# FP4 weights: rounding them in their own layout and turning the values, instead of turning ratios and scales apart

### What is the reference?

```python
def fp4_quant_dequant(x):          # blocks of 16 along the last dim
    xb = x.reshape(shape[:-1] + (shape[-1] // 16, 16))
    scale = jnp.maximum(jnp.max(jnp.abs(xb), axis=-1, keepdims=True) / 6.0, 1e-12)
    idx = jnp.searchsorted(_MID, jnp.abs(xb / scale))
    return (_GRID[idx] * jnp.sign(xb / scale) * scale).reshape(shape)   # grid 0 .5 1 1.5 2 3 4 6

def fp4_linear(x, w):
    return jnp.einsum('bsk,nk->bsn', fp4_quant_dequant(x), fp4_quant_dequant(w))

xn = _layernorm(x)
q, k = gelu(xn @ Wq.T + bq) + 0.21, gelu(xn @ Wk.T + bk) + 0.21     # 16 heads of 8
v = xn @ Wv.T + bv
z = 1.0 / (einsum('bhnd,bhd->bhn', qh, kh.mean(axis=2)) + 1e-06)
kv = einsum('bhnd,bhne->bhde', rope(k) * n**-0.5, v * n**-0.5)
res = einsum('bhnd,bhde->bhne', rope(q), kv) * z + xn
x = x + layernorm(res) * gamma + beta
h = silu(fp4_linear(_layernorm(x), w_gate)) * fp4_linear(_layernorm(x), w_up)   # 128 -> 352
x = x + fp4_linear(h, w_down)                                       # 352 -> 128
```

### What does the change do?

The ratio and its square become the moving operand of the rounding products, 384 columns at once, with the scaled identity as the stationary one; the rounded weight is no longer turned by them. VectorE multiplies it by the block scales, read straight from the array of block scales with each repeated 16 times, into w_value. TensorE then turns w_value and ScalarE copies it to w_t. The widened scales, w_wide, and their turned copy, w_scale_t, are gone. All engines have new orders of calls. The declarations of buffers and semaphores, which change with this, are left out.

```diff
...
@@ -444,9 +442,10 @@
 
             def weight_values(a):
                 dve.wait_ge(w_grid_product, a + 1)
-                dve.wait_ge(w_scale_t_done, a + 1)
-                nc.vector.scalar_tensor_tensor(out=w_t[:, a], in0=grid_lane[w_lane[a]][:, 0:HIDDEN_PAD], scalar=-FLOOR,
-                                               in1=w_scale_t[:, a], op0=ALU.add, op1=ALU.mult).then_inc(w_t_done, 1)
+                nc.vector.scalar_tensor_tensor(out=w_value[:, a].rearrange("p (b k) -> p b k", k=FP4_BLOCK),
+                                               in0=grid_lane[w_lane[a]][:, 0:HIDDEN_PAD].rearrange("p (b k) -> p b k", k=FP4_BLOCK),
+                                               scalar=-FLOOR, in1=spread_blocks(w_scale[:, a], W_BLOCKS),
+                                               op0=ALU.add, op1=ALU.mult).then_inc(w_value_done[a], 1)
 
             def centred_pair(j):
                 return guarded(x1_c[:, j, 1:1 + PAIR * X_GUARDED])
@@ -518,40 +517,40 @@
             rope_keys(0)
             weight_amax(GATE)
             weight_amax(UP)
+            rope_keys(1)
             key_heads()
-            rope_keys(1)
             weight_amax(DOWN)
-            invert_denominators(0)
-            weight_scales()
-            mask_heads()
-            widen_z(0)
-            invert_denominators(1)
             place_eps(0)
             place_eps(1)
+            weight_scales()
+            invert_denominators(0)
             place_eps(2)
+            invert_denominators(1)
+            widen_z(0)
             widen_z(1)
+            mask_heads()
             queries_over_den(0)
+            queries_over_den(1)
             even_queries(0)
             odd_queries(0)
-            queries_over_den(1)
+            odd_queries(1)
+            place_eps(3)
             even_queries(1)
-            place_eps(3)
-            odd_queries(1)
+            weight_values(GATE)
             times_gamma(0)
             times_gamma(1)
-            weight_values(GATE)
+            weight_values(UP)
             add_attention(0)
             add_attention(1)
             times_gamma(2)
             x1_amax(0)
             times_gamma(3)
             x1_ratio(0)
-            weight_values(UP)
             add_attention(2)
             add_attention(3)
+            weight_values(DOWN)
             x1_values(0)
             x1_amax(1)
-            weight_values(DOWN)
             x1_ratio(1)
             hidden(0)
             hidden_amax(0)
@@ -674,26 +673,26 @@
                 nc.gpsimd.memset(h_square[:, :, HIDDEN:], 0.0).then_inc(pads_set, 1)
 
             set_pads()
+            make_identity()
             set_power()
-            make_identity()
             make_head_mask()
             make_centring()
             in_rstds(0)
             in_rstds(1)
             turn_keys(0)
             turn_keys(1)
+            add_beta()
             weight_below()
             weight_ratio(GATE)
             weight_ratio(UP)
             weight_ratio(DOWN)
-            add_beta()
             res_rstds(0)
             res_rstds(1)
             widen_x1(0)
-            x1_means()
             x1_rstds(0)
             widen_x1(1)
             x1_rstds(1)
+            x1_means()
             widen_hidden(0)
             hidden_below(0)
             pool_hidden_ratio(0, 1)
@@ -731,11 +730,6 @@
                 act.wait_ge(rope_loaded, 16)
                 nc.scalar.mul(rope[:, :, 2 * COUPLES:], rope[:, :, 0:COUPLES], -1.0).then_inc(rope_done, 1)
 
-            def widen_weight(a):
-                act.wait_ge(w_scale_done, 1)
-                nc.scalar.copy(w_wide[:, a].rearrange("p (b k) -> p b k", k=FP4_BLOCK),
-                               spread_blocks(w_scale[:, a], W_BLOCKS)).then_inc(w_wide_done, 1)
-
             def lifts():
                 act.wait_ge(identity_done, 1)
                 nc.scalar.mul(plus_lift[:, :], identity[:, :], LIFT)
@@ -750,9 +744,9 @@
                 act.wait_ge(kv_c_product, 1)
                 nc.scalar.copy(flat(kv_c[:, :, :]), kv_bank[:, P:3 * P]).then_inc(kv_c_done, 1)
 
-            def weight_scale_t(a):
-                act.wait_ge(w_scale_turned, a + 1)
-                nc.scalar.copy(w_scale_t[:, a], scale_lane[w_lane[a]][:, 0:HIDDEN_PAD]).then_inc(w_scale_t_done, 1)
+            def keep_weight(a):
+                act.wait_ge(w_turned, a + 1)
+                nc.scalar.copy(w_t[:, a], scale_lane[w_lane[a]][:, 0:HIDDEN_PAD]).then_inc(w_t_done, 1)
 
             def res_variance(t):
                 act.wait_ge(res_product, t + 1)
@@ -844,48 +838,45 @@
             start_loads()
             load_gelu()
             lifts()
-            place_biases(0)
             centre_input(0)
             centre_input(1)
+            place_biases(0)
+            place_biases(1)
             centre_input(2)
-            place_biases(1)
             keep_xn(0)
+            negative_sines()
+            keys(0)
             keep_xn(1)
-            negative_sines()
             centre_input(3)
-            keys(0)
+            values(0)
+            queries(0)
             keys(1)
-            queries(0)
-            values(0)
             values(1)
             mean_of_beta()
+            centre_beta()
             queries(1)
-            centre_beta()
             load_silu()
-            widen_weight(GATE)
-            widen_weight(UP)
+            weight_square(GATE)
             keep_kv()
-            weight_square(GATE)
-            widen_weight(DOWN)
             weight_square(UP)
-            weight_scale_t(GATE)
+            weight_square(DOWN)
             res_variance(0)
             res_variance(1)
             centre_gamma(0)
             centre_gamma(1)
             res_variance(2)
             res_variance(3)
-            weight_square(DOWN)
+            x1_variance(0)
             centre_gamma(2)
-            x1_variance(0)
-            weight_scale_t(UP)
+            keep_weight(GATE)
+            keep_weight(UP)
             centre_gamma(3)
             x1_square(0)
             x1_scale_t(0)
-            weight_scale_t(DOWN)
             x1_variance(1)
             x1_variance(2)
             x1_variance(3)
+            keep_weight(DOWN)
             silu_of(0)
             x1_square(1)
             x1_scale_t(1)
@@ -894,17 +885,17 @@
             place_x1(0)
             hidden_square(0)
             silu_of(3)
+            place_x1(1)
             hidden_scale_t(0)
             hidden_square(1)
-            hidden_scale_t(1)
-            place_x1(1)
             place_x1(2)
             place_x1(3)
+            hidden_scale_t(1)
             hidden_square(2)
+            hidden_scale_t(2)
+            hidden_square(3)
+            hidden_scale_t(3)
             outputs(0)
-            hidden_square(3)
-            hidden_scale_t(2)
-            hidden_scale_t(3)
             outputs(1)
             outputs(2)
             outputs(3)
@@ -1029,34 +1020,40 @@
                     last = nc.tensor.transpose(to[:, at:at + P], wide[:, at:at + P], identity[:, :])
                 return last
 
-            def weight_scale_turn(a):
-                pe.wait_ge(w_wide_done, a + 1)
+            def turn_weight(a):
+                pe.wait_ge(w_value_done[a], 1)
                 if a == GATE:
                     pe.wait_ge(kv_c_done, 1)
                 elif a == UP:
                     pe.wait_ge(q_even_done, PAIRS)
                     pe.wait_ge(q_odd_done, PAIRS)
                 else:
-                    pe.wait_ge(w_scale_t_done, 1)
-                turned_scales(scale_lane[w_lane[a]], w_wide[:, a], HIDDEN_PAD).then_inc(w_scale_turned, 1)
+                    pe.wait_ge(w_t_done, 1)
+                for at in range(0, HIDDEN_PAD, P):
+                    last = nc.tensor.transpose(scale_lane[w_lane[a]][:, at:at + P], w_value[:, a, at:at + P], identity[:, :])
+                last.then_inc(w_turned, 1)
 
             def weight_floor(a):
                 if a == DOWN:
-                    pe.wait_ge(w_t_done, 1)
+                    pe.wait_ge(w_value_done[GATE], 1)
                 floored(grid_lane[w_lane[a]], HIDDEN_PAD)
 
             def weight_grid(a):
                 pe.wait_ge(lifts_done, 1)
                 pe.wait_ge(w_square_done, a + 1)
-                rounded(grid_lane[w_lane[a]], HIDDEN_PAD, w_square[:, a], w_ratio[:, a]).then_inc(w_grid_product, 1)
+                to = grid_lane[w_lane[a]][:, 0:HIDDEN_PAD]
+                nc.tensor.matmul(to, plus_lift[:, :], w_square[:, a], start=False, stop=False, skip_group_check=True)
+                nc.tensor.matmul(to, off_tie[:, :], cut(w_ratio[:, a]), start=False, stop=False, skip_group_check=True)
+                nc.tensor.matmul(to, minus_lift[:, :], w_square[:, a], start=False, stop=True, skip_group_check=True
+                                 ).then_inc(w_grid_product, 1)
 
             def x1_scale_turn(j):
                 pe.wait_ge(x_wide_done, j + 1)
-                pe.wait_ge(w_scale_t_done, j + 2)
```

(57 more changed lines are left out.)

### What did one profiled run look like?

One profiled execution on the slowest core, in us unless ns is written; L12 is line 12 of the kernel. 1 busy time (PEld: TensorE's weight loads), 2 busy tenths in 40 slices (PEclk: granted clock), 3 DMA queues, 4 the chain that ended last, 5 costly groups with the idle time before them and its releaser, 6 DMA issues.

```text
span 37.4 us, 833 instructions; the slowest of 8 cores (36.7 to 37.4 us)
## 1 busy us (share of the span) xinstructions
PE 32.6 (87%) x238; PEld 24.6 (66%) x238; DVE 25.7 (69%) x85; ACT 26.5 (71%) x79; POOL 18.3 (49%) x47
## 2 busy tenths in 40 slices
PE   1999996999999999999990799999999999999500
PEld 1333363588778698789970697665668996999300
DVE  0700897400899989999999979798998999390000
ACT  0695099539897996996799995972487999923400
POOL 3968077000071649997729509807879791000000
PEclk9999999999999999999999999999999999999999
DMA  0079685999870000000000000000000000200231
GB/s 0 0 157 306 108 116 136 287 292 268 279 294 22 0 0 0 0 0 0 9 18 0 9 0 0 0 0 0 0 0 0 0 0 18 65 6 0 70 111 30
DMA packets 2548, 2.43 MB, mean 65 GB/s; under 512 B 240, under 2 KB 2416, under 8 KB 2544
## 3 DMA queue, kind: packets, MB, share of 16 engines
q1 hardware_dynamic: 2400, 2.25, 23.0%
q10 hardware_dynamic: 144, 0.13, 1.0%
HBM read 2.11 MB, written 0.26 MB: 64 GB/s over the span
## 4 chain that ended last, share of the span: by engine, by line
PE 67%; DVE 9%; DMA 8%; ACT 6%; issue 3%; DVEq 0%
DMA x_in<-in_x 8%; PE bank L1111 7%; PE bank L1029 7%; PE bank L1073 7%; PE bank L1083 6%; PE bank L939 5%; PE bank L1020 4%; PE bank L966 3%; PE bank L1023 3%; PE bank L1021 3%; PE bank L1014 3%; PE bank L1005 3%; PE bank L930 3%; PE bank L950 3%; DVE stats L337 2%
## 5 line engine op out<-in xcount | busy, mean ns | idle before, releaser
L915 PE MATMUL bank<-const-bfloat16-1.0 128*128 128x512 bf16 x13 | 5.5, 579 | 0.8 <-PEq L1238 0.8
L915 PEld LDWEIGHTS bank<-const-bfloat16-1.0 128*128 128x128 bf16 x13 | 1.8, 142 | 3.3 <-issue 3.3
L628 POOL TENSOR_TENSOR k_turned<-k_rope 128x256 f32<-128x256 f32 x2 | 1.5, 726 | 5.0 <-DVE k_rope L367 5.0
L801 ACT ACTIVATE silu<-bank,x_rstd 128x352 f32<-128x352 f32 x4 | 2.2, 550 | 1.8 <-PE bank L1073 1.8
L367 DVE SCALAR_TENSOR_TENSOR k_rope<-k,rope 128x256 f32<-128x256 f32 x4 | 1.5, 419 | 2.5 <-ACT k L719 2.5
L1073 PE MATMUL bank<-w_t,xq_t 128*128 128x352 f32 x8 | 3.1, 472 | 0.0
L1111 PE MATMUL bank<-w_t,hq_t 128*128 128x128 f32 x24 | 3.1, 279 | 0.0
L1083 PE MATMUL bank<-w_t,xq_t 128*128 128x352 f32 x8 | 3.1, 466 | 0.0
L1111 PEld LDWEIGHTS bank<-w_t,hq_t 128*128 128x128 f32 x24 | 2.8, 192 | 0.0
L1014 PE MATMUL bank<-floor_row,const-bfloat16-1.0 128*128 128x384 bf16 (+1 forms) x9 | 2.8, 315 | 0.0
L504 DVE SCALAR_TENSOR_TENSOR hq_t<-bank,h_scale_t 128x384 f32<-128x384 f32 x4 | 2.2, 554 | 0.7 <-ACT h_scale_t L810 0.6
(11 more groups left out here) (136 smaller groups left out, 106.8 us busy)
## 6 DMA issues: line engine op xcount, KB each, us to landing
w_ffn<-in_w_ffn SPq DMA_DIRECT2D x3, 192.0 KB, 5.7
q_tables<-in_q_tables SPq DMA_DIRECT2D x1, 512.0 KB, 6.6
rope<-in_rope SPq DMA_DIRECT2D x1, 256.0 KB, 5.8
out<-y SPq DMA_DIRECT2D x4, 64.0 KB, 1.6
x_in<-in_x ACTq DMA_DIRECT2D x1, 128.0 KB, 3.2
x_in<-in_x SPq DMA_DIRECT2D x1, 128.0 KB, 3.0
bias_rows<-in_bias_rows SPq DMA_DIRECT2D x1, 128.0 KB, 3.4
w_kv<-in_w_kv SPq DMA_DIRECT2D x1, 128.0 KB, 4.1
```

The lines of the kernel that those rows point to most:

```text
L915: return nc.tensor.matmul(to[:, :], nc.const_aps.tensor(1.0, [P, P], BF16), nc.const_aps.tensor(1.0, [P, 512], BF16), start=True, stop=True)
```

### How long did it take before?

| what | value |
|---|---|
| time before, median of 3 | 39.31 us (39.25 to 39.33) |
| the profiled execution's own time | 39.21 us |
| its span, slowest core | 37.4 us (cores 36.7 to 37.4) |
| TensorE busy (PE) | 32.6 us, 87% |
| ScalarE busy (ACT) | 26.5 us, 71% |
| VectorE busy (DVE) | 25.7 us, 69% |
| GpSimd busy (POOL) | 18.3 us, 49% |
| share of TensorE in the chain that ended last | 67% |
| granted TensorE clock | full in all 40 slices |

### What happened to the run time?

New time over old: 1.036, so slower.

| | before | changed |
|---|---|---|
| time, median | 39.32 us (39.06 to 39.73, 6 runs) | 40.72 us (40.57 to 41.42, 6 runs) |
| profiled execution, its slowest span | 39.21 us, 37.4 us | 40.77 us, 38.9 us |
| ratio | | 1.036, 95% interval 1.031 to 1.041 |
| TensorE / ScalarE / VectorE / GpSimd busy | 32.6 / 26.5 / 25.7 / 18.3 us | 34.6 / 25.4 / 25.8 / 18.4 us |

The account below looks back on a forecast made before the run. TensorE, busy 87% of the span, was taken to set the end, given when the first gate product can start. From 39.31 us, -0.11 (floor) - 0.1 (third hidden square) = -0.2 gave 39.1 us, range 38.5 to 39.8.

Parts of the forecast that it names:

- What bounds the kernel: TensorE, almost without a gap: Whole kernel: TensorE, busy 87% of the span and almost gapless from the first gate product on, sets the end.
- The second projection starts about 1 us later: Early part: second xn copy stands behind rope table (8.45) and first keys on ScalarE, delaying the second projection about 1 us.
- this is absorbed: Ahead of attention: block scales, done by VectorE before the denominators, absorb most of the delay; attention's products start about as before.
- strongest way to be slower: Late second xn copy not absorbed, denominators, attention and all behind 0.5 us later: 39.6 us; chance of slower overall 0.34.
- Widening taken off ScalarE ends no wait on the chain: ScalarE: three widenings, 0.91 + 0.50 = 1.41 us, are removed, but none of them ends a wait on the chain.
- three wide products cost what nine narrow ones did: TensorE's weight rounding: three wide products stream the same columns as nine narrow ones, so TensorE gains nothing.
- the turn and copy behind the values do not delay the first gate product: Weight path: turn and ScalarE copy after the values lengthen the path to weights, ready early, not that of the activations.
- The first x values, taken as unchanged: VectorE: DOWN values, about 0.56, now precede the first x values, whose end at 22.43 is taken as unchanged.
- 0.2 us gained behind the first gate product: TensorE's later stages: floor product moved ahead and earlier third hidden square together, -0.11 - 0.1 = -0.2 us.
- The floor moved ahead: TensorE: one floor product moves ahead of the first gate product, taking 0.11 us off what follows.
- the wait of 0.13 for the third hidden square: Behind the gate products: the third hidden tile's square comes earlier, taking away most of a 0.13 us wait.

### Why was the prediction wrong?

It said 39.1 us, faster by 0.2; the changed kernel takes 40.72 us against 39.32. The main cause is TensorE's clock: the new orders of the early part leave TensorE, ahead of about 13 us, with key sums and denominators of 1 to 32 columns and few wide products, and in some cores of every execution the granted clock then falls from full to half (2.4 to 1.2 GHz), mostly for 3.4 us. Such cores span 38.3 to 39.3 us, the others 36.6 to 38.0, and the slowest core is the time. That it is the narrowness of these products that lets the clock fall is the likely reading; it was not isolated.

What shows it: with three unread 512-column products added in that stretch the changed kernel kept its clock and took 39.63 us against 41.01 without them, side by side. With only the new orders of TensorE, ScalarE and VectorE up to the denominators, and the weights handled as before, the kernel took 42.59 us against 39.24, with 3 to 5 cores below full clock in each of four executions, against 2 of 13 executions with any such core; some 2.5 us of that is the clock, the rest shows on cores at full clock too. The new handling of the weights is thus not what costs most of the time: with the clock held, the changed kernel is 0.2 to 0.4 us longer than the kernel before.

Point by point:

- *What bounds the kernel: TensorE, almost without a gap; durations by the rows of the kernel before.* The step that failed. The prediction took every TensorE duration as given and never asked whether the new orders would keep the clock that these rows were measured at. The page before shows full clock in all 40 slices, the page after half clock in three and part of a fourth; the key-value products take 1.87 us of the chain against 0.54 + 0.70 = 1.24 before. The first gate product, whose start the prediction rightly took as what counts, starts 20.0 us behind the first x statistic on core 2, which lost the clock, and 18.7 us behind it on core 0, which did not (before: 18.7 and 18.3). The Trainium skill (TensorE: Matmul & The Clock Gate, Part 1: The HAM clock gate) states that the array has these two levels and that the grant follows its recent activity. The trace agrees on the two levels, 1.00 and 0.50; that TensorE was counted busy for 3.06 of the 3.20 us ahead of the fall shows that its busy share alone did not foretell it.
- *The second projection starts about 1 us later, as the copy of the second half of xn now stands behind the rope table on ScalarE; this is absorbed, because VectorE does the block scales in the meantime.* Half right. On core 2 the copy starts at 8.89 instead of 7.39 us, the second key and value projection at 9.35 instead of about 8.3. On cores at full clock, from the first x statistic to the first attention product the median is 12.5 us (five cores) against 12.0 before (eight): about half was absorbed, 0.5 us was not. That the block scales are what absorbed it was not tested. The prediction named this, with 0.5 us and 39.6 us in total, as its strongest way to be slower. The delay was right, but that 39.63 us was measured with the added products is in part luck: it holds 0.2 us for these products, and the 0.2 us that the sum takes off for later stages did not come. And the prediction priced the late projection as a delay and not by what it leaves TensorE to do meanwhile.
- *Widening taken off ScalarE ends no wait on the chain; three wide products cost what nine narrow ones did; the turn and copy behind the values do not delay the first gate product.* Right. ScalarE's busy time fell by 1.1 us with nothing gained. The three wide products take 0.16 + 0.17 + 0.16 = 0.49 us of the chain, nine of 0.06 before took about the same. From the first attention product to the first gate product it is 6.23 us on core 0, 6.30 before. The first x values, taken as unchanged although the DOWN values now stand ahead of them, start 5.73 us behind that attention product on core 0, 5.82 before: right too, but for the 0.5 us with which attention itself is late.
- *0.2 us gained behind the first gate product.* Wrong in the size: from that product to the last output copy it is 34.92 - 22.25 = 12.67 us on core 0 against 34.72 - 22.06 = 12.66. The floor moved ahead did save its 0.11, and the wait of 0.13 for the third hidden square is gone. But the floor of the first hidden tile, which stood where TensorE would have waited, now takes 0.16 at a place where it has no wait to fill (where it stood, the third gate products now take 0.73 in the chain of core 2, with a wait, instead of 0.59), and the floor of the third hidden tile waits 0.15 for the first hidden values. Moving work ahead of one wait moved the wait.
- *Why the range missed.* 38.5 to 39.8 us held every case with the clock kept, and none with the clock lost.

What stays open: which of the early orders is the one that matters, the late second projection (it starts about 1 us later) or the wide products taken out from among the narrow ones. Two kernels were made to separate them: the changed one with TensorE's order put back from the key sums on (44.74 us), and the kernel before with only TensorE's wide products moved away from the narrow ones (42.4 us). They ran on chips where the kernel before lost its clock too (42.1 and 42.3 us), so they decide nothing. Nor has any run shown the cure by order: with the old early orders put back, the changed kernel took 42.87 us on such a chip, with cores below full clock in all 11 executions. The added products also filled small waits of TensorE, so work instead of waiting and wide instead of narrow work were not told apart by them; that a core which had been idle for only 0.04 of 3.20 us lost its clock with the old early orders speaks against the waits. Why the half clock lasts 3.4 us in most such cores of the changed kernel and 6.8 us in most with the early orders alone was not tested either; the traces show only that TensorE is idle for 0.5 of the first 6.0 us there, after it has become slow.

### What carries over to other kernels?

Durations read from a trace hold only while the clock holds: before reordering TensorE's work, look at what each stretch consists of, not only at its busy share, which was 3.06 of 3.20 us just ahead of the fall. Here new orders that took wide products out of a stretch of very narrow ones, and delayed a projection, saved nothing and cost 1.4 us by the clock. Look at the granted clock of every core and several executions, since a kernel on the edge loses it in some only, and a few short unread products at the thin place are a cheap test and can be the cure: three cost 0.2 us where the clock had held, and made the kernel that lost it 1.4 us shorter.

### What did the runs show of the hardware?

- The clock fell while TensorE was counted busy for 3.06 of the 3.20 us ahead of it (before the change: 3.18 of 3.20, no fall), and on a core with the old early orders, on another chip, behind 3.16 of 3.20. The Trainium skill (TensorE: Matmul & The Clock Gate, HAM oscillation — how this bites in real kernels) explains losses in a kernel by long idle gaps behind DMA waits; here there was no such gap, TensorE on core 2 being idle for 0.14 us in that stretch.
- Cores with the same program and nearly the same timeline part: core 7 of the changed kernel's profiled execution ran the same narrow products as core 2, 0.5 us later and idle as little (0.14 us), and kept full clock.
- The kernel before was itself near the edge: with cores at reduced clock it took 41.7 to 42.9 us, in 2 of 13 executions on one chip, 12 of 13 on another and 6 of 7 on a third. With three unread products it gave up 0.2 us where it held its clock; the changed kernel with them was at 39.9 to 40.4 us on the chip where the kernel before took 42.1.
- One fall can cost more than it mostly does in the changed kernel: at a mean clock of 0.956 (half clock for 3.4 us) a core is about 1.6 us longer than those at full clock, at 0.915 with the early orders alone (half clock for 6.8 us) about 2.5 us.
